# Wide attention: the rows of maxima of four heads go into the score banks first, in quarters of the array

### Which function is being tuned?

```python
q = (x @ Wq).reshape(B, L, H, DH)            # L = 2048, H = 16, DH = 64
k = (x @ Wk).reshape(B, L, KV, DH)           # KV = 4
v = (x @ Wv).reshape(B, L, KV, DH)
q = q * cos + _rotate_half(q) * sin
k = k * cos + _rotate_half(k) * sin
qg = q.reshape(B, L, KV, G, DH)
attn = jnp.einsum('bqkgd,bskd->bkgqs', qg, k) * DH ** (-0.5)
attn = jax.nn.softmax(attn, axis=-1)         # exp(scores - row maximum) / sum
out = jnp.einsum('bkgqs,bskd->bqkgd', attn, v).reshape(B, L, H * DH)
return out @ Wo
```

### What was edited?

The product with the maxima moves from the end of each score's sum to its beginning, and for all four heads it is issued at the head of the step, ahead of the maxima's products and behind the values of the step before. Its rows lie in partitions 32j and 32j + 1 for head j, and each product takes just those two rows, in one quarter of the array. The claims of all four banks move with it. The rows are brought by two transfers where four were.

```diff
@@ -1013,6 +1013,7 @@
 
 
 
+
     G = H // 4
     UNITS = G * CH
     STEPS = UNITS * TT
@@ -1039,7 +1040,7 @@
         neg_max = sb("neg_max", [P, 16])
         max_parts = sb("max_parts", [P, 32], F16)
         max_rows = sb("max_rows", [32, 2, P], F16)
-        m_rows = sb("m_rows", [P, 2, 2, CW], F16)
+        m_rows = sb("m_rows", [P, 2, CW], F16)
         sums = sb("sums", [P, 2, 4, CW])
         sum_sb = sb("sum_sb", [P, CW])
         sums_t = sb("sums_t", [P, 16])
@@ -1101,9 +1102,8 @@
             def put_rows(u):
                 sp.wait_ge(ring_taken, entry["turn", u, 0] + 1)
                 for part in range(2):
-                    for b in range(2):
-                        sp.dma_start(m_rows[part:P:64, u % 2, b, :],
-                                     max_rows[part * 16 + 8 * b:part * 16 + 8 * b + 8, u % 2, :]).then_inc(rows_in, 16)
+                    sp.dma_start(m_rows[part:P:32, u % 2, :],
+                                 max_rows[part * 16:part * 16 + 16, u % 2, :]).then_inc(rows_in, 16)
 
             def put_sums(u):
                 sp.wait_ge(ring_taken, entry["sum", u, 0] + 1)
@@ -1151,20 +1151,22 @@
             def claim(key):
                 after(pe, ring_taken, entry[key] - S_BANKS + 1)
 
+            def open_scores(s):
+                for j in range(4):
+                    claim(("score", s, j))
+                    rows = slice(32 * j, 32 * j + 2)
+                    nc.tensor.matmul(psum[:, bank(("score", s, j)), :], row_unit[rows, :], m_rows[rows, s // TT % 2, :],
+                                     start=True, stop=False)
+
             def score_pair(s, j0):
                 g, c, kt = unit_of(s)
-                for j in (j0, j0 + 1):
-                    claim(("score", s, j))
                 for k, (q, key) in enumerate(PRODUCTS):
                     for j in (j0, j0 + 1):
                         rows = slice(64 * (j % 2), 64 * (j % 2) + 64)
-                        nc.tensor.matmul(psum[:, bank(("score", s, j)), :], key_at(key, g, j, kt * P, P),
-                                         q[rows, 2 * g + j // 2, c * CW:c * CW + CW], start=k == 0, stop=False)
-                for j in (j0, j0 + 1):
-                    rows = slice(64 * (j % 2), 64 * (j % 2) + 64)
-                    nc.tensor.matmul(psum[:, bank(("score", s, j)), :], row_unit[rows, :],
-                                     m_rows[rows, s // TT % 2, j // 2, :], start=False,
-                                     stop=True).then_inc(ring_ready, 1)
+                        mm = nc.tensor.matmul(psum[:, bank(("score", s, j)), :], key_at(key, g, j, kt * P, P),
+                                              q[rows, 2 * g + j // 2, c * CW:c * CW + CW], start=False, stop=k == 2)
+                        if k == 2:
+                            mm.then_inc(ring_ready, 1)
 
             def turn(u):
                 pe.wait_ge(parts_ready, u + 1)
@@ -1203,6 +1205,10 @@
             pe.wait_ge(consts_set, 3)
             for p in range(STEPS + OFF + PV_LAG):
                 s = p - OFF
+                if 0 <= s < STEPS:
+                    if s % TT == 0:
+                        pe.wait_ge(rows_in, 32 * (s // TT + 1))
+                    open_scores(s)
                 if p < STEPS:
                     max_pair(p, 0)
                 if p < TT:
@@ -1212,8 +1218,6 @@
                     nc.tensor.matmul(psum[:, bank(("v", p, 0)), 0:2 * P], xn[:, p * P:(p + 1) * P], w_v[:, :],
                                      start=True, stop=True).then_inc(ring_ready, 1)
                 if 0 <= s < STEPS:
-                    if s % TT == 0:
-                        pe.wait_ge(rows_in, 64 * (s // TT + 1))
                     score_pair(s, 0)
                     score_pair(s, 2)
                 if p < STEPS:
@@ -1233,7 +1237,7 @@
         def _(act):
             def copy_rows(u):
                 act.wait_ge(ring_ready, entry["turn", u, 0] + 1)
-                after(act, rows_in, 64 * (u - 1))
+                after(act, rows_in, 32 * (u - 1))
                 nc.scalar.copy(max_rows[:, u % 2, :],
                                psum[0:32, bank(("turn", u, 0)), 0:P // 2].bitcast(F16)).then_inc(ring_taken, 1)
 
@@ -1354,7 +1358,7 @@
 
             nc.gpsimd.memset(row_unit[:, :], MAX_UNIT).then_inc(consts_set, 1)
             nc.gpsimd.memset(ones[:, :], 1.0).then_inc(consts_set, 1)
-            nc.gpsimd.memset(m_rows[:, :, :, :], 0.0).then_inc(consts_set, 1)
+            nc.gpsimd.memset(m_rows[:, :, :], 0.0).then_inc(consts_set, 1)
             for s in range(STEPS):
                 if s > TT and s % TT == SCALE_STEP:
                     scale_out(s // TT - 1)
```

### What does the profiler show before the change?

How to read it: one execution, slowest core, us unless ns; L and a number is a source line. 1 busy time by engine, 2 the same in 40 slices (tenths; PEclk the granted TensorE clock), 3 DMA queues, 4 the chain that set the end, 5 groups by cost and what they waited for, 6 DMA issues and landing times. The chain is left out here.

```text
span 4336.6 us, 74135 instructions
## 1 busy us (share of the span) xinstructions
PE 3814.3 (88%) x30090; PEld 1341.2 (31%) x30090; DVE 3390.8 (78%) x3555; ACT 2661.3 (61%) x4847; POOL 404.8 (9%) x315
## 2 busy tenths in 40 slices
PE   5888888688888877799999999999889788888889
PEld 2222223222222232233333333333244322222243
DVE  6999993599999537698888889898411399999455
ACT  2999996269999822245445444544433279999734
POOL 1000000100000015000000000000012200000036
PEclk6999998779999988899999999999989789999989
DMA  2000000110000011000000000000021100000021
GB/s 66 2 5 5 2 5 10 56 19 5 2 5 5 4 37 26 1 6 6 11 6 6 6 11 6 6 11 6 11 83 34 47 7 5 2 5 5 4 76 42
DMA packets 54766, 71.25 MB, mean 16 GB/s; under 512 B 20608, under 2 KB 32529, under 8 KB 53777
## 3 DMA queue, kind: packets, MB, share of 16 engines
q1 hardware_dynamic: 53856, 65.40, 5.6%
q10 hardware_dynamic: 576, 1.18, 0.1%
HBM read 55.41 MB, written 8.00 MB: 15 GB/s over the span
## 5 line engine op out<-in xcount | busy, mean ns | idle before, releaser
L777 DVE TENSOR_REDUCE att_tile_max<-psum 128x2 f32<-128x1024 f32 x1536 | 1745.7, 1211 | 40.6 <-PE psum L625 40.3
L761 ACT ACTIVATE att_probs<-psum 128x512 f32<-128x512 f32 x3072 | 1630.5, 597 | 113.5 <-PE psum L637 77.4
L656 PE MATMUL psum<-att_probs,v_ext 128*32 128x256 f32 x12288 | 984.8, 393 | 29.2 <-ACT att_o_sb L746 29.2
L1268 ACT ACTIVATE att_probs<-psum,exp_scale 128x512 f32<-128x512 f32 x1024 | 619.6, 688 | 574.6 <-PE psum L1165 574.6
L625 PE MATMUL psum<-k_all,q_all 24*128 24x512 f16 x3072 | 627.8, 405 | 248.6 <-DVE att_tile_max L777 186.3
L1287 DVE TENSOR_REDUCE att_tile_max<-psum 128x2 f32<-128x1024 f32 x512 | 626.9, 1224 | 188.0 <-PE psum L1146 179.1
L637 PE MATMUL psum<-q_all,k_all 26*128 26x512 f16 x3072 | 676.3, 388 | 3.7
L1316 DVE TENSOR_TENSOR att_sums<-att_sums,att_probs 128x1024 f32<-128x1024 f32 x448 | 558.7, 1250 | 22.1 <-ACT att_probs L1268 22.1
L1182 PE MATMUL psum<-att_probs,att_v_all 128*64 128x512 f32 x2048 | 495.5, 605 | 0.0
L625 PEld LDWEIGHTS psum<-k_all,q_all 24*128 24x128 f16 x3072 | 145.7, 91 | 931.8 <-DVE att_tile_max L777 841.5
L656 PEld LDWEIGHTS psum<-att_probs,v_ext 128*32 128x32 f32 x12288 | 244.8, 108 | 381.4 <-issue 314.5
(11 more groups left out here) (319 smaller groups left out, 2868.7 us busy)
## 6 DMA issues: line engine op xcount, KB each, us to landing
moe_gate<-gates_dram SPq DMA_DIRECT2D x64, 256.0 KB, 3.3
att_inverse_all<-inv SPq DMA_DIRECT2D x64, 128.0 KB, 2.9
moe_w<-in_l_w SPq DMA_DIRECT2D x24, 256.0 KB, 5.7
k_all<-k SPq DMA_DIRECT2D x36, 96.0 KB
q_all<-q SPq DMA_DIRECT2D x36, 96.0 KB
k<-proj_parts SPq DMA_DIRECT2D x12, 256.0 KB, 2.1
q<-proj_parts SPq DMA_DIRECT2D x12, 256.0 KB, 2.5
att_inverse_all<-inv SPq DMA_DIRECT2D x36, 64.0 KB
```

Of the source, the lines that this page charges most:

```text
L656: mm = nc.tensor.matmul(psum[32 * j:32 * j + 32, O_BANK, at], v_ext[:, kt, 4 * g + j, :], probs[:, 4 * (s % SLOTS) + j, at], start=kt == 0 ...
L761: nc.scalar.activation(probs[:, 4 * (s % SLOTS) + j, :], psum[:, bank(("score", s, j)), :], ACT.Exp, scale=float(8 ** -0.5) / HALF_SCALE * ...
L777: nc.vector.tensor_reduce(tile_max[:, (p // TT) % 2, j0:j0 + 2, i // CH, i % CH], psum[:, 2 * (n % 2):2 * (n % 2) + 2, :], AX.X, ALU.max). ...
L1268: nc.scalar.activation(probs[:, 4 * (s % SLOTS) + j, :], psum[:, bank(("score", s, j)), :], ACT.Exp, scale=exp_scale).then_inc(ring_taken, 1)
```

### What were the times without the change?

| | |
|---|---|
| time, median of 3 runs | 4338.98 us (4338.15 to 4343.28) |
| profiled execution, its own time | 4338.36 us |
| its span in the profile | 4336.6 us |
| TensorE matmuls busy, whole span | 3814.3 us (88%) |
| VectorE busy, whole span | 3390.8 us (78%) |
| ScalarE busy, whole span | 2661.3 us (61%) |
| product that adds the maxima (L1165) | x1024, first at 1788.8 us, last at 3094.4 us |
| reduction of a pair of heads (L1287) | x512, median 1225 ns, 1692.2 to 3021.6 us |
| from 2500 to 2600 us | PE busy 99.38 of 100.00 us, VectorE 89.71, ScalarE 48.34, granted clock 1.00 |

### What did the forecast say?

The prediction took TensorE, its matmuls busy 99% of the stage, as the bound. From 4339 us it added 22.5 us of stalls, subtracted 4 us for the last steps and 2 us over 237 steps: about 4356 us, range 4335 to 4378.

### Faster or slower?

Change in run time: +0.94%.

The changed kernel takes 4380.64 us (4376.42 to 4382.34), the kernel before, on the same chip, 4338.56 us: a ratio of 1.0094, interval 1.0078 to 1.011. The forecast was 4356 us with a range of 4335 to 4378: the direction was right, the size was not.

What follows compares the result with a forecast made beforehand.

Steps and rivals of the forecast that it cites:

- No gain comes home: Between maxima pairs: the second can't start before 2.15 us (2.38 before); TensorE arrives at 1.94 us and waits 0.21 us.
- the four quarters, if they overlap as two halves do: Head of each ordinary step: the group of four quarters costs 0.216 us, making the step 4.98 us against 4.99.
- The stalls behind sum and y: Opening after a sum or y: the fourth bank waits for its copy, 0.75 us, 30 times, 22.5 us.
- The last 19 steps: Final steps, without maxima: each saves 0.2 us, about 4 us in all.

### Why the prediction had the direction and missed the size

The prediction was wrong in its size: it gave +17 us (4356, at most 4378), and the change cost 42 us. One term of its sum was mis-sized, and its range was too narrow to bear it.

**The main cause, shown.** The 42 us are two losses of nearly the same size, and the gain that should have paid for them doesn't arrive.

- *No gain comes home.* It was forecast that TensorE, with two pairs of products fewer between the starts of the two maxima pairs, would only wait for VectorE's reduction in the one pair of banks: 2.15 us from pair to pair instead of 2.38. The trace has 2.15 us, and the wait names the reduction. With the reductions cut to half their columns that distance falls to 1.96 us (1.94 was forecast for TensorE alone), the step to 4.90 us, and the difference between the changed kernel (4296.26 us) and the one before (4300.12 us), both with the cut, is -4 us instead of +42. This step of the forecast was right.
- *Every ordinary step is 0.10 us longer, 24 us in 237 steps.* It was forecast that the four quarters, if they overlap as two halves do, cost 0.216 us at the head of the step, which would make it 4.98 us. **This is the step that failed.** The quarters do overlap (all four start within 0.01 us), but the opening measures 0.33 us, 0.11 more, and the next products divide the array otherwise. That 0.11 us, missing from the sum, times 237 is 26 us, as much as the whole miss of 25 us (4380.64 against 4356); the other terms that missed, below, nearly cancel. With the opening done by halves in the same place it took 0.44 us, with nothing on top of the streaming (kernel 4395.66 us, ratio 1.0127); with the quarters between halves at the end of the scores, 0.09 us went on entering them and 0.11 us on leaving. In that last kernel the product in quarters costs 0.42 us, against 0.43 us for the two pairs of halves: it saves nothing even there, and the kernel took 4343.96 us, ratio 1.0007. The Trainium skill, in TensorEngine Tiling (Array Packing), section Key Properties, says that changing the tiling mode drains TensorE. By that rule a gap stands at each change and none between products of one mode, and the traces agree: 0.09 to 0.11 us at each change, 0.216 us from pair to pair within one. Two things stay open. No run sends one group of quarters behind another, so the 0.216 us of streaming in the 0.33 is taken from the halves. And the weights of the first pair behind the quarters are loaded only when that pair starts, while within one division they are loaded 0.22 us ahead; a load takes 0.10 us, and no run tells whether the 0.11 us is time to empty the array or this load, no longer hidden.
- *The stalls behind sum and y: 30 of about 0.75 us, 22.5 us.* They were forecast at 0.75 us each and 22.5 us in all, since the opening claims four banks at once and the last of them waits until ScalarE has copied the sum or the output product that was issued just ahead. The trace shows the fourth opening starting 0.75 us after the other three. With sum and y issued ahead of the values and nothing else changed, a step with a sum fell from 6.86 to 6.09 us (5.99 before the change), a step with a y from 7.74 to 7.01 (6.91 before), and the kernel to 4360.68 us, ratio 1.0049 against 1.0094. Right, and right in size.

**Smaller terms.** The last 19 steps, which have no maxima, were to save 0.2 us each; they save 0.05 (3.65 us against 3.70), 1 us and not 4; in 15 of them the opening takes 0.38 us or 0.39. A step in each of 14 units, in which an addition on VectorE runs long (2.3 us before the change, where others take 1.2), was not in the sum: with its neighbour it took 10.48 us on average before and takes 10.33 us now, 0.15 us less instead of 0.20 us more. And the first two steps with scores are 1.1 us shorter together.

**The ledger**, by starts of exponentials: 237 x 0.10 + 30 x 0.75 - 14 x 0.35 - 19 x 0.05 - 1.3 = 39 us, with 0.35 and 1.3 us as what those pairs and the first two steps save against 0.10 us more each. From the first exponentials to those of the last step the traces have 1343.72 us against 1304.28, 39.4 us more, and the first comes 2.4 us later (1792.25 against 1789.86). These 2.4 us are not shown to be the change's: in the kernel with sum and y issued ahead of the values, which has the changed kernel's order up to there, the first exponential comes at 1787.74 us.

**The range.** Its upper end lay 22 us above the forecast, 0.09 us for each of 237 steps, on a term that rested on an "if"; the missing 0.11 us was more. No row had measured a change between quarters and halves, but the timeline of the kernel before shows another change of shape, from the last maxima pair to the products with the values:

```profile
2006.36 0.38 PE L1146 MATMUL psum<-k_lo,q_hi 64*128 64x512 f16 x2
2006.66 1.94 PE L1182 MATMUL psum<-att_probs,att_v_all 128*64 128x512 f32 x8
```

The pair is followed after 0.30 us, not 0.216. That 0.1 us was the least to be allowed for.

### What carries over to other kernels?

Before a product is moved to a narrower division of the array, add what it costs to enter and to leave it: here 0.09 to 0.11 us each time, together about as much as one pair of 512 columns (0.216 us), so a single group of four quarters between halves is worth nothing. Before work is taken out from between two products that share a bank, ask whether it was hiding the reader of that bank: here removing 0.43 us of it only uncovered a floor of 2.15 us. And when claims on a ring are gathered at the head of a step, look at what entered the ring last in the step before; issuing that earlier left the ordinary step at its 5.10 us and took the stall away.

### What did the runs show of the hardware that was not expected?

- A change of shape costs nearly the same in three cases: 0.31 to 0.33 us from the start of the last product of 512 columns before it to the next product, for halves to quarters, quarters to halves and halves to the products with the values (128 rows by 64 columns). A single quarter product, left alone by the stall behind y, was followed by halves after 0.31 us too (2022.89 to 2023.20), so it isn't the number of quarters. An exception is 15 of the last 19 steps of the changed kernel, where the fourth quarter starts 0.07 us behind the first and the scores follow 0.38 us after the first; why is open.
- Two rows of a quarter take no less time than 64 rows of a half: the openings have 0.385 us in the profile, the halves 0.377 (ends of products are modelled there, so this is a weak reading).
- A disturbed step can be cheaper in a slower kernel: where GpSimd scales the outputs and an addition on VectorE runs long, two steps went from 10.48 to 10.33 us. Part of it is that the addition itself runs long in only 9 of the 14 units, and less long (1.9 to 2.1 us where it was 2.3). And idle time of VectorE can absorb it: with the reductions cut to half in the kernel before, the addition still took 2.3 us, and the two steps took 9.99 us, as two ordinary ones.
